# Attention and FFN kernel: bf16 weights read in place as the upper halves of their float32, ranges from column norms, the first x2 turned by TensorE

## The diff under test

The bf16 copies `g_hi` and `h_hi` go: `w_hi` is a view of every second 16-bit word of the float32 weights, and the matmuls read it with a stride of two words. `round_weights` goes but for the W3 weights. The maxima over the weights go as well: TensorE multiplies each 128x128 block of upper halves with itself and sums over the blocks (`norms`), the largest entry of that 128x128 result is the largest squared column norm, and the bounds for the scales are worked out from it; for the second bound GpSimd takes a square root (`root_B`). The low part of the gate weights is subtracted by VectorE instead of GpSimd. The first batch's x2 is turned by four TensorE transposes into a bank (`turn_first_x2`), from which ScalarE and VectorE make its high and low part. `keep_warm` has fewer matmuls in the ramp. The order of calls on all engines is another one, in the ramp, in the repeated step and in the end; of the lists only the start of TensorE and VectorE is shown.

```diff
 
-    S12_MAX, G_MAX, H1A_MAX, H1B_MAX, SH1_MAX = range(5)
-    MAXIMA = 5
+    S12_MAX, G_MAX, H1_MAX, SH1_MAX = range(4)
...
-        h_hi = sb("h_hi", [P, 2 * K * H], bf16)
-        g_hi, g_mid, g_lo = (sb(f"g_{c}", [P, GATED], bf16) for c in ("hi", "mid", "lo"))
+        g_mid, g_lo = (sb(f"g_{c}", [P, GATED], bf16) for c in ("mid", "lo"))
+
+        w_hi = w_raw[:, :].bitcast(bf16).rearrange("p (w h) -> p w h", h=2)[:, :, 1]
         low_bits = sb("low_bits", [P, len(WEIGHT_PARTS)], f32)
...
             load_weights(1)
             load_x(3)
             load_weights(4)
-            turn_x2(0)
+            load_x(4)
             turn_x2(1)
-            load_x(4)
+            turn_x2(2)
             load_x(5)
-            turn_x2(2)
             load_x(6)
-            turn_x2(3)
             store(0)
             load_x(7)
...
 
+            def turn_first_x2():
+                pe.wait_ge(x2n_ready, 1)
+                for t in range(T):
+                    mm = nc.tensor.transpose(first_x2_bank[:, t * P:(t + 1) * P], x2n[:, t, :], ident[:, :])
+                mm.then_inc(x2T_landed[0], 16)
+
...
                     return [(w_raw[:, col:col + P], full)]
-                w = w3_hi[:, col - W3:col - W3 + P] if col < H1 else h_hi[:, col - H1:col - H1 + P]
+                w = w3_hi[:, col - W3:col - W3 + P] if col < H1 else w_hi[:, col:col + P]
                 return [(w, hi), (w, lo)]
 
             def gated(general, b, m):
                 if b == 0 and m == GATED_ORDER[0][0]:
-                    pe.wait_ge(w_ready[0], 1)
+                    pe.wait_ge(w_loaded[0], 16)
                     if general:
                         pe.wait_ge(g_lo_ready, 1)
                 if m == GATED_ORDER[b][0]:
-                    pe.wait_ge(x2T_landed[b % TWO], 16 * (b // TWO) + 16)
+                    if b == 0:
+                        pe.wait_ge(x2_lo_ready, 1)
+                    else:
+                        pe.wait_ge(x2T_landed[b % TWO], 16 * (b // TWO) + 16)
                 hi, lo = (x2T[:, b % TWO, half, :, :].rearrange("p t s -> p (t s)") for half in range(2))
                 for bank, first in ((hid_bank[2 * (m % 2)], W1), (hid_bank[2 * (m % 2) + 1], W2)):
                     w = slice(first + m * P, first + (m + 1) * P)
-                    pairs = [(g_hi[:, w], hi), (g_hi[:, w], lo)]
+                    pairs = [(w_hi[:, w], hi), (w_hi[:, w], lo)]
...
+            def norms(n):
+
+                first, last = ((W1, W3), (H1, H2))[n]
+                for part in ((0,), (1, 2))[n]:
+                    pe.wait_ge(w_loaded[part], 16)
+                tiles = [w_hi[:, col:col + P] for col in range(first, last, P)]
+                matmuls(norm_bank[n][:, 0:P], [(w, w) for w in tiles]).then_inc(norms_done[n], 1)
+
             def turn_maxima():
...
             def start():
-                keep_warm(16)
+                keep_warm(12)
                 turn_x(0)
                 keep_warm(11)
+                scores(0, 2)
                 scores(0, 0)
+                scores(0, 1)
                 scores(0, 3)
-                scores(0, 2)
-                scores(0, 1)
-                keep_warm(7)
+                norms(0)
+                norms(1)
                 shift(0, 3)
                 shift(0, 1)
+                shift(0, 2)
+                turn_maxima()
                 shift(0, 0)
-                shift(0, 2)
-                keep_warm(8)
+                keep_warm(4)
+                spread_maxima()
                 pe.wait_ge(exp_done[3], 1)
                 turn_x(1)
                 pe.wait_ge(exp_done[0], 1)
                 pe.wait_ge(exp_done[1], 1)
+                attend(0, 1)
+                attend(0, 3)
                 attend(0, 0)
-                turn_maxima()
-                attend(0, 3)
-                attend(0, 1)
                 attend(0, 2)
-                keep_warm(8)
                 gather_low()
                 scores(1, 3)
                 pe.wait_ge(exp_done[2], 1)
                 scores(1, 2)
-                spread_maxima()
-                pe.wait_ge(att_n_ready, 1)
-                scores(1, 0)
-                pe.wait_ge(att_n_ready, 1)
-                scores(1, 1)
 
             def main(general):
                 def ramp():
+                    pe.wait_ge(att_n_ready, 1)
+                    scores(1, 0)
+                    pe.wait_ge(att_n_ready, 1)
+                    scores(1, 1)
+                    keep_warm(2)
+                    shift(1, 1)
                     shift(1, 3)
+                    turn_first_x2()
                     shift(1, 0)
-                    shift(1, 1)
                     shift(1, 2)
-                    keep_warm(2)
                     pe.wait_ge(exp_done[3], 2)
                     turn_x(2)
                     keep_warm(3)
                     pe.wait_ge(exp_done[0], 2)
                     pe.wait_ge(exp_done[1], 2)
-                    attend(1, 3)
-                    attend(1, 0)
                     attend(1, 1)
-                    attend(1, 2)
                     pe.wait_ge(low_known, 1)
                     pe.wait_ge(b_scaled, 2)
                     gated(general, 0, 0)
-                    scores(2, 3)
-                    gated(general, 0, 1)
+                    attend(1, 3)
+                    attend(1, 0)
+                    attend(1, 2)
                     pe.wait_ge(exp_done[2], 2)
...
             def high_x2(b):
+                if b == 0:
+                    act.wait_ge(x2T_landed[0], 16)
+                    nc.scalar.copy(x2T[:, 0, 0, :, :].rearrange("p t s -> p (t s)"), first_x2_bank[:, :]).then_inc(x2_hi_ready, 1)
+                    return
...
             def low_x2(b):
                 dve.wait_ge(x2_hi_ready, b + 1)
+                if b == 0:
+                    hi, lo = (x2T[:, 0, half, :, :].rearrange("p t s -> p (t s)") for half in range(2))
+                    minus(lo, first_x2_bank[:, :], hi).then_inc(x2_lo_ready, 1)
+                    return
...
-            def largest_weight(c):
-                dve.wait_ge(w_loaded[c], 16)
-                nc.vector.tensor_reduce(maxima[:, G_MAX + c:G_MAX + c + 1], w_raw[:, WEIGHT_PARTS[c]], AX.X, ALU.max,
-                                        apply_absolute_value=True).then_inc(maxima_ready, 1)
-
-            def diagonal_of_maxima():
+            def largest_norm(n):
+                dve.wait_ge(norms_done[n], 1)
+                nc.vector.tensor_reduce(maxima[:, G_MAX + n:G_MAX + n + 1], norm_bank[n][:, 0:P], AX.X, ALU.max).then_inc(maxima_ready, 1)
+
...
+            def limit_A():
                 dve.wait_ge(maxima_spread, 1)
-                nc.vector.tensor_scalar(max_w[:, :], hid_bank[1][:, G_MAX:G_MAX + 1], 1e-9, None, ALU.max).then_inc(max_w_ready, 1)
...
+            def bound_A():
                 dve.wait_ge(max_w_ready, 2)
-                nc.vector.scalar_tensor_tensor(a_bound[:, :], max_w[:, :], max_w[:, 0:1], s12[:, 0:1],
-                                               ALU.mult, ALU.mult).then_inc(a_bound_ready, 1)
+                nc.vector.tensor_scalar(a_bound[:, :], max_w[:, :], s12[:, 0:1], float(D), ALU.mult, ALU.mult).then_inc(a_bound_ready, 1)
...
+            def limit_B():
+                dve.wait_ge(maxima_spread, 1)
+                nc.vector.tensor_scalar(largest_h1[:, :], hid_bank[1][:, H1_MAX:H1_MAX + 1], 1e-18, float(H), ALU.max, ALU.mult).then_inc(b_limited, 1)
...
+            def bound_B():
                 dve.wait_ge(b_limited, 2)
-                nc.vector.scalar_tensor_tensor(b_bound[:, :], largest_h1[:, :], largest_sh1[:, 0:1], a_bound[:, :],
+                dve.wait_ge(b_root_ready, 1)
+                dve.wait_ge(a_bound_ready, 1)
+                nc.vector.scalar_tensor_tensor(b_bound[:, :], b_root[:, :], largest_sh1[:, 0:1], a_bound[:, :],
                                                ALU.mult, ALU.mult).then_inc(b_bound_ready, 1)
+
...
-            def round_weights(c):
-                part = WEIGHT_PARTS[c]
-                dve.wait_ge(w_loaded[c], 16)
-                if c == 0:
-                    out = g_hi[:, :]
-                elif c == 5:
-                    out = w3_hi[:, :]
-                else:
-                    out = h_hi[:, part.start - H1:part.stop - H1]
-                nc.vector.tensor_copy(out, w_raw[:, part]).then_inc(w_ready[c], 1)
+                nc.vector.tensor_scalar(b_scale[:, :], b_inverse[:, :], B_RANGE, None, ALU.mult).then_inc(b_scaled, 1)
+
+            def round_w3():
+                dve.wait_ge(w_loaded[5], 16)
+                nc.vector.tensor_copy(w3_hi[:, :], w_raw[:, W3:H1]).then_inc(w3_ready, 1)
+
+            def low_gated():
+                dve.wait_ge(g_mid_ready, 1)
+                minus(g_lo[:, :], g_rest, g_mid[:, :]).then_inc(g_lo_ready, 1)
 
...
             def start():
                 x_statistics(0)
                 aggregate(ln_x, 0)
-                multiply_columns()
                 largest_columns()
```

(190 more changed lines are left out.)

962 lines of the change are left out of this document (470 added, 492 removed).

## The computation

```python
x = x + layernorm(attention(layernorm(x), w_lhs, w_rhs))      # scores = (x*w_lhs)(x*w_rhs)^T, softmax, times x
x = x + layernorm(ffn(layernorm(x)))

def ffn(x):                                                   # 128 -> 512 -> 512 -> 512 -> 128
    h = silu(tlin(x, w1_w, w1_s)) * tlin(x, w2_w, w2_s)
    h = gelu(tlin(h, h1_w, h1_s))
    h = gelu(tlin(h, h2_w, h2_s))
    return tlin(h, w3_w, w3_s)                                # tlin(x, w, s) = (x w^T) * s
```

## The kernel as it stood

| what | before |
|---|---|
| median of 3 runs | 480.3 us (479.06 to 481.16) |
| the profiled execution's own time | 480.81 us |
| its span in the profile | 478.4 us |
| TensorE matmuls (PE) busy | 456.1 us, 95% |
| VectorE (DVE) busy | 420.9 us, 88% |
| ScalarE (ACT) busy | 409.4 us, 86% |
| GpSimd (POOL) busy | 247.9 us, 52% |
| DMA transposition of x2, 16 of them | 3.1 us median from issue to landing |

### One profiled run, no edit

How to read it: one execution, slowest core, us unless ns; L and a number is a source line. 1 busy time by engine, 2 the same in 40 slices (tenths; PEclk the granted TensorE clock), 3 DMA queues, 4 the chain that set the end, 5 groups by cost and what they waited for, 6 DMA issues and landing times.

```text
span 478.4 us, 8244 instructions
## 1 busy us (share of the span) xinstructions
PE 456.1 (95%) x2660; PEld 261.7 (55%) x2660; DVE 420.9 (88%) x1238; ACT 409.4 (86%) x725; POOL 247.9 (52%) x266
## 2 busy tenths in 40 slices
PE   7968999999999999999999999999999999999994
PEld 6736455555555555555545555555545555544463
DVE  5999999999898989989898999989989898778476
ACT  3736999899898989999999999989898899889984
POOL 4662445573816446484636457474544539253524
PEclk9997999999999999999999999999999999999998
DMA  8001040010211020020311111010200003010101
GB/s 305 26 3 23 1 68 1 7 39 2 66 45 24 0 67 1 24 44 1 46 45 23 45 21 46 23 25 0 67 22 19 5 2 45 1 45 0 23 24 66
DMA packets 22699, 16.03 MB, mean 34 GB/s; under 512 B 17664, under 2 KB 17920, under 8 KB 22656
## 3 DMA queue, kind: packets, MB, share of 16 engines
q1 hardware_dynamic: 22656, 15.48, 12.9%
HBM read 7.09 MB, written 4.19 MB: 24 GB/s over the span
## 4 chain that ended last, share of the span: by engine, by line
PE 70%; DVE 16%; ACT 8%; POOL 2%; issue 2%; POOLq 0%; ACTq 0%
PE hid_bank L367 37%; PE hid_bank L298 8%; PE score_bank L298 6%; PE score_bank L367 4%; PE score_bank L325 3%; DVE row_max L2063 3%; DVE hA L2102 2%; PE score_bank L303 2%; PE score_bank L338 2%; PE score_bank L340 2%; PE score_bank L339 2%; DVE hB_lo L2113 2%; PE hid_bank L309 2%; ACT hC L1379 1%; DVE hA_lo L2108 1%
## 5 line engine op out<-in xcount | busy, mean ns | idle before, releaser
L367 PE MATMUL hid_bank<-hA_hi,h_hi 128*128 128x512 f16 x256 | 97.6, 381 | 1.5 <-DVE hA L2102 1.5
L2747 POOL TENSOR_TENSOR hC_lo<-hC,hC_hi 128x512 fp32r<-128x512 f32 x60 | 75.4, 1277 | 44.0 <-ACT hC_hi L1383 43.9
L367 PE MATMUL hid_bank<-hA_lo,h_hi 128*128 128x512 f16 x256 | 97.0, 379 | 0.0
L367 PE MATMUL hid_bank<-hB_hi,h_hi 128*128 128x512 f16 x240 | 91.1, 380 | 2.0 <-DVE hB_lo L2113 1.9
L367 PE MATMUL hid_bank<-hB_lo,h_hi 128*128 128x512 f16 x240 | 90.9, 379 | 0.0
L298 PE MATMUL hid_bank<-x2T,g_hi 128*128 128x512 f16 x256 | 65.0, 381 | 1.4 <-DVE hA L2102 1.2
L2113 DVE SCALAR_TENSOR_TENSOR hB_lo<-hB,b_scale,hB_hi 128x512 f16<-128x512 f32 x64 | 52.5, 853 | 6.7 <-ACT hB_hi L1375 6.1
L2102 DVE SCALAR_TENSOR_TENSOR hA<-hid_bank,s_scaled,gate 128x512 f32<-128x512 f32 x64 | 47.1, 744 | 10.4 <-ACT gate L1359 10.3
L1379 ACT ACTIVATE hC<-hid_bank,sh_scaled 128x512 f32<-128x512 f32 x60 | 41.0, 689 | 17.1 <-PE hid_bank L367 17.0
L1416 ACT ACT_TABLE_LOAD x42 | 53.9, 1283 | 1.4 <-PEq L2939 0.7
L1341 ACT ACTIVATE exps<-score_bank 128x512 f32<-128x512 f32 x64 | 39.6, 619 | 13.6 <-PE score_bank L325 13.4
(11 more groups left out here) (128 smaller groups left out, 1091.7 us busy)
## 6 DMA issues: line engine op xcount, KB each, us to landing
x_in<-x_dram SPq DMA_DIRECT2D x16, 256.0 KB, 3.0
out_dram<-y_out SPq DMA_DIRECT2D x15, 256.0 KB, 2.3
w_raw<-weights_dram SPq DMA_DIRECT2D x5, 512.0 KB, 6.5
w_raw<-weights_dram SPq DMA_DIRECT2D x1, 256.0 KB, 5.5
x2T<-x_split SPq DMA_TRANSPOSE x16, 3.1
out_dram<-y_out SPq DMA_DIRECT2D x2, 128.0 KB, 1.7
columns<-columns_dram SPq DMA_DIRECT2D x1, 9.5 KB, 2.4
```

The costliest lines, as they stand in the source:

```text
L367: mm = nc.tensor.matmul(bank[:, :], lhs, rhs, start=(k == order[0] and n == 0), stop=(k == order[-1] and n == len(pairs) - 1))
L2747: nc.gpsimd.tensor_tensor(hC_lo[:, m, :], hC[:, m, :], hC_hi[:, m, :].bitcast(f32), ALU.subtract).then_inc(hC_lo_ready[m], 1)
```

## Expected

TensorE was taken to bound the kernel from about 60 us, VectorE the ramp before. Net 4.5 us of VectorE work plus 0.3 us of clock gave 4.8 us, 480.3 to 475.5 us, range 472.0 to 480.0.

## Measured

Change in run time: -1.0%.

The changed kernel takes 475.81 us (475.56 to 476.04, 4 runs) against 480.53 us for the kernel before on the same chip (479.06 to 481.16, 4 runs): 0.9895 of it, with a 95% interval of 0.9875 to 0.9915. The profiled execution took 476.04 us, with a span of 474.2 us.

What follows compares the result with a forecast made beforehand.

Steps and rivals of the forecast that it cites:

- Where the kernel is bound: Whole kernel: TensorE sets the time from about 60 us on; the ramp before that is VectorE's.
- VectorE's shed work: Ramp: 6.9 us of maxima and roundings go, 5.0 us counted ahead of x's normalisation, 0.5 us returns; net 4.5 us.
- The low part: Ramp, VectorE: subtracting the low part of the gate weights costs about 0.7 us, behind the normalisation of x.
- The DMA transposition: Ramp, first x2: its 3.1 us would be next on the path; transposes, copy and subtraction replace it, so nothing added.
- The clock: Ramp, 30 to 40 us: the dip to a granted clock of 0.73 gets shallower, worth 0.3 us.
- The order: Main stage: half the idle share of 80 to 100 us, spread over 350 us, would lose 6.7 us: about 482 us.
- Weight loads with a stride of two words: TensorE: the strided weight loads stay hidden behind the matmuls, so no cost was counted.

## Review

### Why the prediction was right, and where its steps were not

It was right in direction and size: 475.5 us was forecast and 475.8 us measured. That the two are 0.3 us apart is partly luck, as several steps missed and their errors cancelled. The main cause of the gain of 4.7 us is a shorter ramp: the first layer of batch 0 starts at 47.4 instead of 50.5 us, and the lead grows to 4.7 us by the sixth batch. After that an undisturbed batch takes 27.1 to 27.2 us in both kernels, so TensorE's full main stage carries the lead to the end, less 0.5 us. The ramp is shorter because VectorE lost work, because the new order leaves VectorE few waits for the other engines, and because 12 filler matmuls (`keep_warm`) instead of 16 stand ahead of the first transposition of x. With the 6.9 us of VectorE work put back into the changed kernel it took 481.0 us. In the old order of calls the in-place weights and norms alone, with the first x2 still turned by the DMA, took 477.8 us, 2.7 us of the 4.7 us; with the first x2 turned by TensorE as well they took 479.3 us.

Not all of the lead is the ramp's. 0.7 of the 4.7 us come from one stall in the profiled execution of the kernel before, where TensorE waits 0.84 us for VectorE's `hB_lo` in the step from batch 4 to batch 5. With the old lists of calls such a stall came in some executions and not in others: three of four profiled ones had one or more between batches 4 and 10. None of four with the new lists had one. That fits the spread of the times (475.6 to 476.0 us for the changed kernel in 4 executions, 478.5 to 483.0 us for the kernel before in 28), but which of the new calls removes it was not tried.

- **Where the kernel is bound.** The forecast had TensorE from about 60 us on and VectorE in the ramp. That holds: VectorE is busy 9.96 of 10 us from 30 to 40 us after the change, 9.57 us before. But at the very start of the ramp the 16 fillers on TensorE set the time before (the first transposition of x at 8.36 us, right behind them; at 7.45 us after the change).
- **VectorE's shed work, forecast at 4.5 us net.** In the new order that is about its worth: putting the roundings and maxima back cost 5.2 us, in the time and at the third normalisation of x (37.22 against 32.02 us). In the old order the normalisation came only 0.8 us earlier (34.64 us) in the one execution profiled, the slowest of seven, since VectorE then waited 1.26 us for ScalarE's `e_hi` and 0.55 and 0.72 us for GpSimd's inverse roots; in the median time the same kernel gained 2.7 us. The forecast took the whole sum for granted without asking which engine comes next. Between before and after it measured 3.4 us at that normalisation (35.41 to 32.02 us), not 4.5 us, and about 1 us of these is not VectorE's but the four fillers' that the forecast left out. Two terms were too small. The low part costs VectorE 1.6 us and not 0.7 us, which lies behind that normalisation. And the eight `max_diag` took 3.2 us instead of 1.8 us, because one of them took 1.32 us beside a GpSimd addition where the others took about 0.3 us. The missing 1.3 us were won in the batches up to the sixth.
- **The DMA transposition, forecast to be next on the path and so to bring nothing of its own.** The first half is shown: turned by the DMA in the changed kernel, the first x2 costs 4.4 us (480.2 us), nearly all the gain. The transposition (3.1 us from issue to landing in the median before) is felt as 2.5 us at TensorE's first FFN matmul, and more behind it, because attention stands in the same queue and falls into half clock. The second half was a matter of the place: in the old order, with the transposes behind the shifts and two fillers, ScalarE and VectorE idled 1.9 and 2.2 us for them, and the kernel was 1.5 us slower than with the DMA (479.3 against 477.8 us).
- **The clock, forecast to give back 0.3 us.** It gave nothing. The granted clock falls to 1.2 GHz for 6.8 us in both profiled executions, from about 34.6 us before and from about 29.2 us after, each time soon after TensorE had idled for over 3 us (30.2 to 33.7 us before, 24.0 to 27.7 us after). VectorE is full in that gap in both (3.5 of 3.5 us and 3.7 of 3.7 us), so the gap stayed, and the fall came again behind it. The mean from 30 to 40 us is 0.73 before and 0.70 after.
- **The order, taken as a risk only.** The forecast named it as the way to about 482 us and counted nothing for it. It is the larger omission: the changed kernel is 3.5 us faster than the in-place weights, norms and TensorE's x2 in the old order (479.3 against 475.8 us), and 2.0 us faster than the best version in the old order (477.8 us, x2 by the DMA). Three places, mended in the old order (12 instead of 16 fillers ahead of the first transposition, the low part on VectorE, the x2 transposes ahead of two fillers), brought the first layer of batch 0 1.8 of 3.8 us forward, 1.4 us of it at the first transposition; the time of 478.4 us, on another chip, is not clearly below the 479.3 us. What brings the rest was not tried and stays open.
- **Weight loads with a stride of two words, forecast to stay hidden.** The traces bear it out: the bf16 loads from the float32 array take 98 ns each, 97 to 98 ns from the packed copies before, behind matmuls of 380 ns. The Trainium skill, "TensorE: Matmul & The Clock Gate", section "Weight-path perf modes", says that the fast load of 128 weights of a type other than float32 takes packed and strided columns alike; the trace agrees, with the float32 loads of the attention scores at 188 to 189 ns beside it.

The costs measured by undoing one thing each in the changed kernel (5.2 us for the VectorE work, 4.4 us for the DMA, 2.8 us for the low part on GpSimd) and by leaving out the order (3.5 us) add up to 15.9 us, over three times the gain. They are not shares of it. Each undone part makes a wait of its own the last one, and behind that wait the other parts are worth less.

### What to carry to other kernels

When a ramp has one full engine, work taken from it counts only until the next engine's chain ends last: read how much idle time that engine would have ahead of the instruction that matters, and who would end it. Removing 6.9 us from VectorE was worth 0.8 us at the third normalisation in the profiled execution with the old lists (2.7 us in the median time) and 5.2 us with the new ones, in which GpSimd, ScalarE and TensorE's fillers were out of the way. To judge such a change, mark one instruction per batch in both traces and subtract: where the difference grows is where the change acts. Then look at the jumps one by one, in more than one execution, as a wait like the 0.84 us for `hB_lo` is there in one execution and not in the next.

### What the runs showed of the hardware that was not expected

VectorE and GpSimd hold each other up for whole instructions. With the low part on GpSimd, a VectorE multiplication over 4 columns took 2.04 us when it came 0.12 us after the start of a GpSimd subtraction of 2.14 us, and 0.23 us without it; it ended within 0.02 us of the subtraction's end. The changed kernel has such a case too: this `max_diag` took 1.32 us and the seven others of the ramp about 0.3 us:

```profile
26.45 1.26 POOL L2821 TENSOR_TENSOR x<-att_n,x_in 128x512 f32<-128x512 f32 x1 [1.48 <-DVE att_n L2059]
```
```profile
26.48 1.32 DVE L2091 TENSOR_SCALAR max_diag<-ident,row_max 128x128 fp32r<-128x128 f32 x1
```

In the other direction, GpSimd's cast `xn_hi` took 2.81 us in the kernel before, where VectorE was in four two-input subtractions in a row:

```profile
19.79 2.81 POOL L2732 CAST xn_hi<-xn 128x512 f16<-128x512 f32 x1 [3.07 <-DVE xn L2035]
```
```profile
19.64 2.49 DVE L2020 TENSOR_TENSOR e_lo<-exps,e_hi 128x512 f16<-128x512 f32 x4
```

With norms in place of the maxima, in the old order, the same cast ran at 18.24 us, ahead of those subtractions, and took 0.61 us:

```profile
18.24 0.61 POOL L2747 CAST xn_hi<-xn 128x512 f16<-128x512 f32 x1 [3.50 <-DVE xn L2045]
```

The Trainium skill, "SBUF — State Buffer", section "Who interferes with whom", has the rule: the two engines share a pair of ports, and whichever starts first keeps it for its whole instruction. On VectorE's side this concerns a copy, a cast or a multiplication by a scalar in a two-port mode, and an instruction with two inputs in SBUF. The traces agree in both directions.

The first fillers run at half the pace of the later ones, and for a time that differs between executions. They start 0.43 us apart and take 0.63 us at first, and later start 0.23 us apart and take 0.39 us. The first of the faster ones starts at 5.4 us in the profiled execution of the changed kernel, at 7.5 us in that of the kernel before, and at 8.4 and 8.7 us in two with the old order (in-place weights and norms, without and with the first x2 on TensorE). The granted clock reads 1.00 from 0 to 10 us in both the kernel before and the changed one. So the first transposition, behind 16 fillers, starts up to 0.6 us later in one execution than in another (8.36 to 8.95 us), and in the old order that lies on the path.
